# Reordering the last channel block of a spectral mixing kernel: V copied ahead of a split, and the first tile's mix in four parts

**Profiler page.** One profiled execution on the slowest core, in us unless ns is written; L12 is line 12 of the kernel. 1 busy time (PEld: TensorE's weight loads), 2 busy tenths in 40 slices (PEclk: granted clock), 3 DMA queues, 4 the chain that ended last, 5 costly groups with the idle time before them and its releaser, 6 DMA issues.

```text
span 487.1 us, 9814 instructions; the slowest of 8 cores (484.6 to 487.1 us)
## 1 busy us (share of the span) xinstructions
PE 453.8 (93%) x3992; PEld 366.0 (75%) x3992; DVE 292.8 (60%) x594; ACT 192.1 (39%) x368; POOL 93.3 (19%) x93
## 2 busy tenths in 40 slices
PE   3669999999999999999987899999999999999996
PEld 3559867588776887768753577888888888888885
DVE  0223346743468544684597467777777777777762
ACT  1114578634776547764695222212221122112210
POOL 2000000100001000000020144344334443444340
PEclk9899999999999999999998889999999999999999
DMA  8996447784456856768214379998898788885113
GB/s 244 323 344 211 165 167 250 239 331 165 157 190 207 336 174 167 260 198 331 83 26 174 95 236 269 259 252 250 259 258 248 218 242 250 241 239 207 65 66 129
DMA packets 49563, 103.76 MB, mean 213 GB/s; under 512 B 3056, under 2 KB 35824, under 8 KB 41584
## 3 DMA queue, kind: packets, MB, share of 16 engines
q1 hardware_dynamic: 49072, 102.08, 66.1%
q0 software_dynamic: 448, 1.06, 0.8%
HBM read 69.58 MB, written 33.55 MB: 212 GB/s over the span
## 4 chain that ended last, share of the span: by engine, by line
PE 81%; DVE 6%; DMA 6%; issue 3%; ACT 2%; SPq 1%; POOL 1%; DVEq 0%; POOLq 0%
PE ps L428 12%; PE ps L378 12%; PE ps L380 12%; PE ps L379 11%; PE ps L403 10%; PE ps L414 6%; PE ps L416 6%; PE ps L462 6%; DMA xbuf<-xw 6%; PE ps L372 6%; DVE E_lo L615 1%; ACT shrunk L532 1%; DVE V L630 1%; PE ps L436 1%; DVE V L631 1%
## 5 line engine op out<-in xcount | busy, mean ns | idle before, releaser
L378 PE MATMUL ps<-u_hi,fuse_hi 128*128 128x512 f32 x256 | 101.7, 397 | 0.9 <-POOL u_lo L697 0.8
L380 PE MATMUL ps<-u_hi,fuse_lo 128*128 128x512 f32 x256 | 101.5, 396 | 0.0
L379 PE MATMUL ps<-u_lo,fuse_hi 128*128 128x512 f32 x256 | 101.2, 395 | 0.0
L403 PEld LDWEIGHTS ps<-cst,xbuf 128*64 128x64 f32 x2048 | 67.8, 142 | 36.9 <-issue 24.2
L403 PE MATMUL ps<-cst,xbuf 128*64 128x66 f32 x2048 | 75.3, 230 | 20.0 <-DMA xbuf<-xw 15.6
L697 POOL TENSOR_TENSOR u_lo<-fuse_raw,u_hi 128x512 fp32r<-128x512 f32 x32 | 41.7, 1304 | 109.6 <-ACT u_hi L497 97.0
L380 PEld LDWEIGHTS ps<-u_hi,fuse_lo 128*128 128x128 f32 x256 | 48.5, 189 | 11.0
L378 PEld LDWEIGHTS ps<-u_hi,fuse_hi 128*128 128x128 f32 x256 | 48.6, 190 | 10.0 <-issue 1.5
L379 PEld LDWEIGHTS ps<-u_lo,fuse_hi 128*128 128x128 f32 x256 | 48.6, 190 | 8.6
L497 ACT ACTIVATE u_hi<-modes 128x512 fp32r<-128x512 f32 x32 | 20.2, 633 | 87.6 <-DVE modes L592 87.6
L697 POOL TENSOR_TENSOR u_lo<-modes,u_hi 128x512 fp32r<-128x512 f32 x32 | 41.4, 1292 | 68.8 <-ACT u_hi L497 54.1
(11 more groups left out here) (49 smaller groups left out, 524.4 us busy)
## 6 DMA issues: line engine op xcount, KB each, us to landing
xbuf<-xw SPq DMA_DIRECT2D x31, 1024.0 KB, 7.8
et<-spill SPq DMA_DIRECT2D x64, 256.0 KB, 4.5
xbuf<-xp SPq DMA_DIRECT2D x16, 1024.0 KB, 9.6
out<-ot_even SPq DMA_DIRECT2D x8, 1024.0 KB, 7.5
spill<-E_hi SPq DMA_DIRECT2D x14, 512.0 KB, 6.9
spill<-E_lo SPq DMA_DIRECT2D x14, 512.0 KB, 7.3
out<-modes SPq DMA_DIRECT2D x7, 1024.0 KB, 7.6
xbuf<-xw SPq DMA_DIRECT2D x2, 512.0 KB, 6.9
```

What stands on the lines that cost most here:

```text
L378: mm(mix_out(o), w_hi, u_hi[m % 2][:, k, :], start=(k == 0), stop=False)
L379: mm(mix_out(o), w_hi, u_lo[m % 2][:, k, :], start=False, stop=False)
L380: return mm(mix_out(o), w_lo, u_hi[m % 2][:, k, :], start=False, stop=(k == CB - 1))
L403: last = mm(bank(n, i // 4)[h0:h0 + H // 2, (i % 4) * SN:(i % 4 + 1) * SN], xc[:, q % XB, c0 + i, h0:h0 + H // 2], f_w, start=True, stop=True)
```

**Timings so far.**

| | before |
|---|---|
| time, median of 3 runs | 489.07 us (488.6 to 490.92) |
| profiled execution, its time | 488.94 us |
| its span, slowest core (core 2) | 487.1 us |
| spans of the 8 cores | 484.6 to 487.1 us |
| mean granted clock, core 2 | 0.985 |
| TensorE busy | 453.8 us, 93% |
| VectorE busy | 292.8 us, 60% |
| ScalarE busy | 192.1 us, 39% |
| GpSimd busy | 93.3 us, 19% |
| TensorE's share of the chain that ended last | 81% |

**Computes.**

```python
Z = jnp.fft.rfft2(x, axes=(-2, -1), norm='ortho')          # (b, c, h, w)
hr, hi = complex_linear(Zr, Zi, w1_real, w1_imag, b1_real, b1_imag)   # 8 blocks of 64 channels
hr, hi = gelu(hr), gelu(hi)
yr, yi = complex_linear(hr, hi, w2_real, w2_imag, b2_real, b2_imag)
yr, yi = softshrink(yr, 0.01), softshrink(yi, 0.01)
Zr_out, Zi_out = jnp.where(mask, yr, Zr), jnp.where(mask, yi, Zi)
y = jnp.fft.irfft2(Zr_out + 1j * Zi_out, s=(h, w), axes=(-2, -1), norm='ortho')
return x + jnp.einsum('oc,bchw->bohw', fuse_w, y)
```

**Patch.** The list of jobs of the last block is put in another order: t 4 stands behind the four i1 jobs, mix 0 (output block 0 of tile 0 alone) ahead of i1 2, and each mix is cut in two, the second half being "mix_next". Both halves share a slot of two banks. After t 3 the free slots are put in another order. ScalarE and VectorE follow a list of their own, COPIES, in which the evacuation of i1 1 stands behind that of t 2 and t 3. The raising of u for tile 0 and block 2 on ScalarE moves from behind i1 2 to ahead of t 2.

```diff
         else:
-            jobs += [("i1", 0, cb), ("i1", 1, cb), ("t", 2, cb), ("t", 3, cb), ("t", 4, cb), ("i1", 2, cb)] + last_rows_back(cb)
-            jobs += [("mix", 0, cb)] + [("i2", j, cb) for j in range(FIRST, len(AHEAD))] + [("mix", 1, cb)]
+            jobs += [("i1", 0, cb), ("i1", 1, cb), ("t", 2, cb), ("t", 3, cb), ("mix", 0, cb), ("i1", 2, cb), ("i1", 3, cb)]
+            jobs += [("t", 4, cb), ("i0", 0, cb), ("mix_next", 0, cb), ("i2", FIRST, cb), ("mix", 1, cb), ("mix_next", 1, cb)]
+            jobs += [("i2", j, cb) for j in range(FIRST + 1, len(AHEAD))]
...
-    for n, (stage, _, _) in enumerate(JOBS):
+    for n, (stage, j, cb) in enumerate(JOBS):
+        if stage == "mix_next":
+            slot_of.append(None)
+            before.append(None)
+            continue
         slot = free.pop(0)
...
+        if (stage, j, cb) == ("t", 3, CB - 1):
+            free = [free[0], free[2], free[3], free[1]]
...
+COPIES = list(JOBS)
+COPIES.remove(("i1", 1, CB - 1))
+COPIES.insert(COPIES.index(("t", 3, CB - 1)) + 1, ("i1", 1, CB - 1))
...
+                elif stage == "mix_next":
+                    for k in range(FIRST):
+                        last = mix(0, 2 * j + 1, k)
...
-                    for o in (2 * j, 2 * j + 1):
-                        for k in range(FIRST):
-                            last = mix(0, o, k)
+                    for k in range(FIRST):
+                        last = mix(0, 2 * j, k)
...
-                    if (j, cb) == (2, CB - 1):
-                        raise_u(0, FIRST - 1)
-
-            for n, job in enumerate(JOBS):
+
+            for job in COPIES:
+                n = JOBS.index(job)
...
+                if job == ("t", 2, CB - 1):
+                    raise_u(0, FIRST - 1)
```

More of the change, by code:

```diff
@@ L352, in taken @@
                 counts = {"s1": {"b_act": n, "b_dve": n}, "s2": {"z_act": n, "z_dve": n}, "l1": {"h_act": n}, "l2": {"y_act": n},
-                          "t": {"v_act": min(n, T_JOBS - 1), "v_dve": n}, "i0": {"e0_act": n}, "i1": {"e_dve": n}, "i2": {"u_ready": n}, "mix": {}}[stage]
+                          "t": {"v_act": min(n, T_JOBS - 1), "v_dve": n}, "i0": {"e0_act": n}, "i1": {"e_dve": n}, "i2": {"u_ready": n}, "mix": {}, "mix_next": {}}[stage]
                 return {name: cb * PER[name] + v for name, v in counts.items()}
@@ L499, in forward_job @@
             def forward_job(n, stage, j, cb):
-                if stage == "mix":
+                if stage in ("mix", "mix_next"):
                     return
@@ L594, in forward_job @@
             def forward_job(n, stage, j, cb):
-                if stage in ("i0", "mix", "l1"):
+                if stage in ("i0", "mix", "mix_next", "l1"):
                     return
```

**Estimate beforehand.** A chain of hand-offs bounds the changed stretch; TensorE, nearly always busy afterwards, carries its saving to the end. The 2.4 us gained, less 0 to 2 us for the clock, nets 1.1 us: 488.0 us, between 485.9 and 490.0.

**Effect.** New time over old: 1.0079, so slower.

The changed kernel is slower: it takes 1.0079 times as long as the kernel before, 95% interval 1.0055 to 1.0102. The median is 492.4 us (491.26 to 495.23, six runs), against 488.85 us for twelve runs of the kernel before.

What follows compares the result with a forecast made beforehand.

Steps and rivals of the forecast that it cites:

- V copied ahead of a split, the mix in the gap: Ahead of i1 2: V copied one split (1.22 us) earlier, nine mix matmuls filling the rest; i1 3 ends some 4.0 us earlier.
- The new wait ahead of i0: The copy of t 4 stands behind both splits on VectorE, so TensorE idles about 2.9 us ahead of i0.
- The uncovered chain: With mix 1 ahead of inverse job (0, 3), its chain to u_lo leaves TensorE about 5 us with two short jobs.
- The gain of 2.4 us: The last mix of tile 0 starts at 283.9 us by the sum, against 286.3: 2.4 us gained.
- The price of the clock: Idle times this long were followed by clocks of 0.59 and 0.66; the same again costs 0 to 2 us.
- The way to the other side: Half clock behind both new idle times, some 2.5 us each, about 491.7 us; slower by over 0.5% had chance 0.07.

**Why the prediction was wrong.**

**The main cause.** In the new order TensorE stands idle for 2.88 us ahead of i0 and for 1.49 and 3.12 us ahead of the last mix of tile 0, and the half clock behind these waits falls on mix matmuls. With the waits filled by matmuls of zeros and nothing else moved, the changed kernel took 488.76 us, a ratio of 1.0001 to the kernel before, where the changed kernel itself stands at 1.0079. Averaged over the eight cores, the stretch from the start of i1 0 to the start of inverse job (2, 1), the i2 job of tile 2 and channel block 1, takes 36.23 us before, 39.17 us after, and 35.94 us with the waits filled.

The kernel before pays for a half clock too, so the half clock is not the whole of it. The one core of the kernel before that kept the full clock in this stretch took 34.63 us. So the half clock costs 1.6 us before and 3.2 us after, and the new order itself is 1.3 us longer at the full clock (35.94 against 34.63 us): 1.6 and 1.3 make the 2.9 us that were measured. The longer order is that of mix 1: with the inverse jobs put back ahead of mix 1, the three cores that never fell to the half clock took 33.4 us.

**Where the 2.9 us arise.** The last mix of tile 0 starts on average 28.7 us behind i1 0 before. After, it starts at 28.3 us on the three cores that keep the full clock behind the wait ahead of i0, and at 29.8 to 31.1 us on the five that do not: 29.6 us on average. So against the average core of before, which mostly has had a half clock by then, the schedule gains 0.4 us there, and the first half clock takes 1.3 us. Against the one core of before that kept the clock (27.1 us) the schedule loses 1.2 us. From there to inverse job (1, 3) nine mix matmuls take 2.06 us before, at 0.23 us each, and 3.86 us after on average, as the second half clock makes most of them 0.43 us each; with the few that follow it costs 2.1 us. The sum is -0.4 + 1.3 + 2.1 = 3.0 us, against the 2.9 us measured. The time grew by 0.79% of 488.85 us, 3.9 us. The time is that of the slowest of eight cores, and in the profiled execution their stretches spread over 38.17 to 40.31 us after. Over six runs of the changed kernel and 24 of the kernel before, the span of the average core grew by 3.4 us, from 485.4 to 488.8 us, and that of the slowest by 3.7 us. In the profiled executions 0.6 us of the average core's growth lies ahead of i1 0, where nothing was changed; why is open.

**V copied ahead of a split, the mix in the gap: right on one core.** The prediction had i1 3 end 4.0 us earlier. Counted from i1 0, it ended at 15.76 us on the core that was read before and at 11.78 us after, 4.0 us earlier, at the full clock on every core. But over the eight cores of before it ended at 14.63 us on average, and at 12.91 us on the one at the full clock. So the average gain was 2.8 us, and the new order's own part of it 1.1 us; the rest was a half clock that went.

**The new wait ahead of i0: right.** 2.9 us were predicted from the two splits and the copy of t 4; 2.88 us were measured on every core. Its weight was missed: with t 4 moved ahead of i1 3 and copied early, the wait is 0.65 us, and the kernel takes 489.06 us with the rest of the change in place.

**The uncovered chain: right in size.** About 5 us with two short jobs in them were predicted; there were waits of 1.49 and 3.12 us on either side of inverse job (1, 2). The same order of mix 1 put into the kernel before gave the same two waits and 492.8 us, a ratio of 1.0080. With the inverse jobs put back ahead of mix 1, the changed kernel took 489.0 us.

**The gain of 2.4 us: wrong, and this is the first step that failed.** The sum had the last mix of tile 0 start at 283.9 us, 28.1 us behind i1 0, which the cores at full clock met within 0.3 us. But it was compared with 286.3 us, the slowest core of the kernel before. That core is the one whose clock had fallen twice: its stretch from i1 0 to inverse job (2, 1) took 38.00 us, against 36.23 us on average over the eight and 34.63 us on the core that never fell. The gain on average was 0.4 us, and at the same clock there was a loss of 1.2 us: the last mix starts at 28.3 us after and at 27.1 us on the full-clock core of before. The prediction counted the half clock that leaves the old order as a gain of the new one, and set only 0 to 2 us against it for the half clock that the new waits bring.

**The price of the clock: wrong, the second step.** The prediction said that waits this long were followed by half clocks, and then priced the whole of it at 0 to 2 us. Measured are 1.3 us behind the first wait and 2.1 us behind the second, 3.4 us together (3.2 us by the run with the waits filled). A stretch of nine mix matmuls right behind a wait pays nearly the whole difference, 0.43 against 0.23 us each, and little behind it has slack to give it back: the next wait, for a u_lo, shrinks from 0.82 to 0.58 us on average, and after it TensorE is busy throughout (100 of 100 us between 340 and 440 us, on every core). The way to the other side that the prediction named, half clocks behind both waits and about 491.7 us, is the one that happened, and a chance of 0.07 was far too small for it.

The Trainium skill, page TensorE: Matmul & The Clock Gate, section What's actually happening, puts it that "the default state is throttled, and activity releases the throttle." This case's rows agree: the granted clock was 0.50, which is 1.2 of 2.4 GHz, in the 5.7 us behind the wait of 3.12 us on the changed kernel's slowest core, and 1.00 in the same place with the wait filled. The section HAM oscillation of the same page of the Trainium skill tells of work that starts at the low clock each time behind a wait for DMA. Here the waits were for VectorE and GpSimd, and the half clock followed all the same, behind the wait ahead of i0 on five of eight cores and behind the later two on all eight.

**What to carry to other kernels.**

When a reordering of TensorE's jobs trades one wait for two, price each new wait as its length plus the half clock behind it, by the matmuls that stand right behind it; here that second term was 3.4 us, against a gain of 0.4 us before the last mix. Take the baseline from all cores, and compare two orders at the same clock: the slowest core of one profile may be the one that has already paid this price, and then every change looks like a gain. Keep a long block of independent matmuls for the time in which the last transfer's chain (here inverse, u, u_hi, u_lo, 4.7 us before the change) runs on the other engines.

**What the runs showed of the hardware.**

- Identical instructions with identical waits got different clocks on different cores: behind the same 2.88 us wait ahead of i0 three cores of the changed kernel kept the full clock and five fell to half, and reached inverse job (1, 0) 17.25 us and 18.4 to 19.3 us behind i1 0. Behind the waits of 1.49 and 3.12 us all eight fell.
- The half clock also came without any long wait: with the wait of 3.09 us in the kernel before filled, five cores fell in mix 1 behind a wait for DMA of 0.5 to 0.7 us and one of 1.02 us. On one of the five TensorE was busy 2.20 of the 4.00 us ahead. That alone does not decide it: a core of the kernel before that kept the full clock was busy 2.21 of the 4.00 us from 276 to 280 us, around a wait of 0.56 us and one of 1.02 us.
- Matmuls that add zeros to an open sum kept the clock at 1.00 behind these waits. Seven of them, 0.87 us each, took 6.1 us of TensorE's idle time and gave back 3.2 us.
